# Moving one batch's product with M ahead of the group's M^3 products

**Trace summary.** One profiled execution on the slowest core, in us unless ns is written; L12 is line 12 of the kernel. 1 busy time (PEld: TensorE's weight loads), 2 busy tenths in 40 slices (PEclk: granted clock), 3 DMA queues, 4 the chain that ended last, 5 costly groups with the idle time before them and its releaser, 6 DMA issues.

```text
span 428.2 us, 6512 instructions
## 1 busy us (share of the span) xinstructions
PE 399.0 (93%) x2015; PEld 345.9 (81%) x2015; DVE 247.9 (58%) x846; ACT 188.1 (44%) x494; POOL 133.5 (31%) x140
## 2 busy tenths in 40 slices
PE   4999999999999999997999999979999999999760
PEld 3779887759888898995888999967898999977760
DVE  5775263453235856682276666651557666828994
ACT  1633322244225545446235446462255555435754
POOL 1122202005521432355313253255113322740451
PEclk9999999998999999998999999998999999999986
DMA  6400101001100010223000102220000000010011
GB/s 222 143 2 1 51 0 50 2 2 47 51 0 2 0 53 0 75 73 101 0 0 0 50 0 73 73 90 11 0 0 0 1 24 24 2 51 0 2 50 49
DMA packets 15509, 14.71 MB, mean 34 GB/s; under 512 B 1380, under 2 KB 10852, under 8 KB 15480
## 3 DMA queue, kind: packets, MB, share of 16 engines
q1 hardware_dynamic: 15192, 14.33, 10.7%
q10 hardware_dynamic: 288, 0.07, 0.1%
HBM read 10.20 MB, written 4.19 MB: 34 GB/s over the span
## 4 chain that ended last, share of the span: by engine, by line
PE 83%; DVE 8%; issue 3%; ACT 2%; DMA 2%; POOL 1%; SPq 1%; DVEq 0%; ACTq 0%; POOLq 0%
PE left L248 13%; PE left L249 13%; PE left L250 13%; PE right_pair L248 8%; PE right_pair L249 8%; PE right_pair L250 8%; PE wide L248 3%; PE wide L249 3%; PE wide L250 3%; DVE res L767 2%; DMA x_in<-in_x 2%; PE tail L250 1%; PE tail L249 1%; PE tail L248 1%; PE turn L958 1%
## 5 line engine op out<-in xcount | busy, mean ns | idle before, releaser
L515 POOL TENSOR_TENSOR adapt<-adapt 128x256 f32<-128x256 f32 x28 | 20.8, 742 | 88.6 <-ACT adapt L439 88.3
L693 DVE TENSOR_TENSOR Z<-right_pair,x_in 128x128 f32<-128x128 f32 x64 | 18.6, 290 | 51.2 <-ACT Z L398 51.2
L492 POOL TENSOR_TENSOR y0T_lo<-xt_in,y0T_hi 128x512 fp32r<-128x512 f32 x16 | 21.0, 1310 | 76.7 <-ACT y0T_hi L383 76.7
L396 ACT ACTIVATE Z_hi<-right_pair 128x128 fp32r<-128x128 f32 x64 | 17.4, 272 | 50.9 <-PE right_pair L250 50.9
L485 POOL TENSOR_TENSOR x_lo<-x_in,x_hi 128x512 fp32r<-128x512 f32 x16 | 20.7, 1291 | 56.3 <-ACT x_hi L375 56.3
L409 ACT ACTIVATE sd<-mv,eps_c 128x4 f32<-128x4 f32 x32 | 9.5, 297 | 58.1 <-DVE mv L714 58.1
L248 PE MATMUL left<-Z_hi,A3T_hi 128*128 128x512 f32 x64 | 26.6, 416 | 4.6 <-DVE Z L702 4.6
L439 ACT ACTIVATE adapt<-tail,a 128x256 f32<-128x256 f32 x56 | 23.4, 468 | 13.5 <-PE tail L250 13.5
L702 DVE TENSOR_TENSOR Z<-left,Z 128x512 f32<-128x512 f32 x16 | 10.9, 690 | 31.5 <-PE left L250 25.4
L415 ACT ACTIVATE outb<-res,nb,r 128x128 f32<-128x128 f32 x64 | 26.0, 482 | 5.9 <-DVE nb L730 5.9
L767 DVE SCALAR_TENSOR_TENSOR res<-wide,s,res 128x256 f32<-128x256 f32 x56 | 27.1, 484 | 2.0
(11 more groups left out here) (215 smaller groups left out, 1185.9 us busy)
## 6 DMA issues: line engine op xcount, KB each, us to landing
x_in<-in_x SPq DMA_DIRECT2D x16, 256.0 KB, 2.8
xt_in<-in_xT SPq DMA_DIRECT2D x16, 256.0 KB, 3.3
out<-outb SPq DMA_DIRECT2D x16, 256.0 KB, 2.5
x<-in_adj SPq DMA_DIRECT2D x4, 256.0 KB, 4.1
wp<-in_W SPq DMA_DIRECT2D x1, 192.0 KB, 4.8
wp_more<-in_W SPq DMA_DIRECT2D x1, 128.0 KB, 4.9
wp<-in_W SPq DMA_DIRECT2D x1, 128.0 KB, 6.3
bias_out<-in_bout SPq DMA_DIRECT2D x1, 128.0 KB, 6.1
```

Source lines behind the costliest of these rows:

```text
L396: nc.scalar.activation(Z2[0][:, t, b * D:(b + 1) * D], bank[:, 2 * D:3 * D], ACT.Copy)
L492: nc.gpsimd.tensor_tensor(yT[0][1][:, b % 2, :], xt_in[:, b, :], f32(yT[0][0][:, b % 2, :]), ALU.subtract).then_inc(xts_low, 1)
L515: nc.gpsimd.tensor_tensor(parts[:, 0, :, :], parts[:, 0, :, :], parts[:, 1, :, :], ALU.add).then_inc(adapt_sum, 1)
L693: v.tensor_tensor(Z0[:, t, b, :], bank[:, 0:D], x_in[:, b, t * D:(t + 1) * D], ALU.add).then_inc(inner_base, 1)
```

**Starting point.**

| of the profiled execution | |
|---|---|
| span | 428.2 us (time of the runs: 430.89 us) |
| TensorE matmul busy | 399.0 us, 93% |
| VectorE busy | 247.9 us, 58% |
| ScalarE busy | 188.1 us, 44% |
| GpSimd busy | 133.5 us, 31% |
| chain that ended last | PE 83%, DVE 8%, issue 3%, ACT 2% |
| L248, left <- Z_hi, A3T_hi (x64) | 26.6 us busy, 4.6 us idle before, ended by DVE Z L702 |

**Computes.**

```python
def _L0_gnn_ref(x, adj_mx, alpha_train, w, d, fc_in_w, fc_in_b, vt):
    x0 = x
    h = jnp.einsum('bnd,ed->bne', x, fc_in_w) + fc_in_b
    alph = jax.nn.sigmoid(alpha_train)[:, None]
    w_eff = w * jnp.clip(d, 0.0, 1.0) @ w.T
    dt = 1.0 / 8
    def euler_step(h, _):
        ax = jnp.einsum('nm,bmd->bnd', adj_mx, h)
        f = alph * 0.5 * (ax - h) + h @ w_eff - h + x0
        return (h + dt * f, None)
    h, _ = jax.lax.scan(euler_step, h, None, length=8)
    return h

def _L1_gnn_ref(x, support0, support1, node_vec1, node_vec2, W, b):
    adaptive = softmax(relu(node_vec1 @ node_vec2), axis=1)
    outputs = [x]
    for adj in (support0, support1, adaptive):
        s = jnp.sum(adj, axis=1)[None, :, None]
        outputs += [x * s, x * s * s]
    return jnp.concatenate(outputs, axis=2) @ W + b

x = layernorm(x + _L0_gnn_ref(x, adj, ...))
x = layernorm(x + _L1_gnn_ref(x, adj, adj, ...))
```

**Modification.** In `STEADY`, `("y1", 0)` now stands before `("O1", 0)` and no longer behind `("O1", 3)`. On TensorE the three-matmul product of batch 0 with M comes ahead of the four M^3 Z2 products; on ScalarE and VectorE its drain comes ahead of theirs. The bank that each of these five stages takes and the counts that they wait for follow from the list, so they change with it. No work is added or left out; `FIRST` and `LAST` stay.

```diff
-        STEADY = [("sqrt",), ("splitx", 0), ("O1", 0), ("O1", 1), ("O1", 2), ("O1", 3), ("y1", 0),
+        STEADY = [("sqrt",), ("splitx", 0), ("y1", 0), ("O1", 0), ("O1", 1), ("O1", 2), ("O1", 3),
                   ("y2", 0), ("O2", 0), ("splitxT", 0), ("stat1", 0), ("O2", 1), ("stat1", 1),
```

**Outcome.** Slower: a run takes 5.4% more time than it did.

The changed kernel takes 454.06 us (median of five runs, 451.94 to 454.4) against 430.43 us; the ratio is 1.0541, with a 95% interval of 1.0516 to 1.0566. It is slower by 23.6 us.

The account below looks back on a forecast made before the run. The prediction took TensorE to bound the kernel, busy for 399.0 of 428.2 us. Its terms were 430.9 + 14.8 + 4.1 + 2.5 = 452.3, less 0.5 for later waits, giving 451.8 us, range 447.5 to 455.

Parts of the forecast that it names:

- The product put first has no input yet, and ready work stands behind it: At the steady loop's head, TensorE meets a product whose input is not there; its in-order queue holds ready products behind.
- Second and third head: Loop head, later two iterations: TensorE idle from 190.61 to about 200.3, 9.7 us instead of 2.3; 14.8 more for both.
- First head: Head of the first iteration: M^3 Z2 products start at 105.3, x's low half ready at 109.36; 4.1 us new idle time.
- Clock: Matmuls after a stall take 0.63 us rather than 0.40; 2 us at the first head, 0.5 for the other two.
- Later waits for VectorE and ScalarE: After the stall, these waits may shrink by some tenths, as both engines catch up during it; 0.5 us taken off.
- The way to the other side: Loop head: split ready because ScalarE ran ahead; 4.6 us wait, some 3 us slow matmuls go; about 423; faster 0.01.

**Why the prediction was right, and where it was not.**

The main cause is TensorE standing still at the head of the loop, 4.71, 9.61 and 9.60 us, for the low half of x, an operand of the product with M that now stands first. GpSimd makes this half from the high one, and ScalarE makes the high one only behind eight scalings and a table load. The three waits are 23.9 us, where the kernel before waits 4.6 us at its heads. With the split of x into its halves moved ahead of the loop's turn, and the product with M still first, the kernel took 431.91 us instead of 454.06; with the split moved and the old order it took 430.53 us, against 430.67 us for the kernel before beside it. The prediction named this wait, and its 451.8 us (447.5 to 455) held the 454.06 measured. Step by step:

- **The product put first has no input yet, and ready work stands behind it.** Right. TensorE did nothing from 196.0 to 205.6 us, while the input of the M^3 products was complete at 197.0 us. The Trainium skill, "PSUM — Partial Sum Buffer", section "Engine vs sequencer instructions", says that matmuls start and complete in program order; the trace agrees, with 8.6 us in which the ready products did not pass the waiting one.
- **Second and third head, 9.7 us of idle time in place of 2.3, 14.8 us for the two.** Right: 9.61 and 9.60 in place of 2.31 and 2.25, 14.65 us. The numbers could be read from the trace before because nothing that makes x ready (scaling, table load, split) waits for the products that were passed: ScalarE's scalings at the second head start 2.9 us after TensorE's last R product ends in both traces.
- **First head, 4.1 us.** Undersized: 4.71 us. The prediction took both ends of this wait from the trace before. In the profile after, the R products ahead ended 1.8 us earlier (103.67 us against 105.47), and the low half came only 1.1 us earlier (108.24 us against 109.36), as it waited for GpSimd, which was at its additions to Z until 107.0 us.
- **Clock, 2 us at the first head and 0.5 us for the other two.** Undersized: 3.7 us in place of 2.5, if all that is left of the loop's growth beside the idle time is put down to it; by head 2.3, 1.3 and 0.1 us. After the three stalls some 10, 14 and 9 matmuls ran at the lower clock, about 0.63 us each and 0.43 us apart instead of 0.23, where the kernel before had none at the first head and some 9 at each of the others.
- **Later waits for VectorE and ScalarE shrink by some tenths, 0.5 us off.** Wrong: they stand unchanged, 2.8 us for the mix's result and 1.6 us for the scaled rows. Inside the loop TensorE waited nowhere but at the heads, so there was no later wait to shrink; it has these waits only behind the loop, where the last group is finished, as in the trace before:

```profile
398.72 0.65 PE L958 MATMUL turn<-ident,x 128*128 128x128 f32 x4 [0.72 <-ACT x L415]
...
403.72 0.66 PE L958 MATMUL turn<-ident,x 128*128 128x128 f32 x4 [0.85 <-ACT x L415]
...
411.52 0.66 PE L248 MATMUL wide<-WP_hi,x2T_hi 128*128 128x384 f32 x1 [2.81 <-DVE res L767]
```

- **The way to the other side: if the split were ready when the loop turns, because ScalarE had run ahead, about 423 us.** Not so with the split alone ahead: the kernel then took 431.91 us. The 4.6 us of waiting do not go, they become 6.7 us, because the product with M now holds a PSUM bank, the place of its result, that ScalarE can drain only behind the scaling and the table load. That step asked when the product may start, and not when its bank comes free; the late ScalarE queue stood behind the product as well as in front of it. If all of ScalarE's queue were ahead, the drain would be early too; no run shows that case.

The mis-sized terms of the first head, the clock and the later waits are 0.6 + 1.2 + 0.5 = 2.3 us short together: the forecast added 20.9 us, the loop in the trace grew by 23.1, the median by 23.6. So the main mechanism was right; two smaller terms were sized too low, and a third, the later waits, had nothing to act on.

The profiled execution gained 21.8 us in span, less than the median's 23.6: the loop took 23.1 us more and what follows it 0.6, and what stands ahead of it ended 1.8 us earlier. In the profile before, the R products at 101 to 104 us ran at 0.52 us each, in the profile after at 0.34, which makes 1.6 of these 1.8 us; whether the other executions lack that stays open, as each kernel has one trace.

**What to carry to other kernels.**

Before a product is moved ahead on an in-order engine, read from the trace when each of its inputs lands, and what is in front of that input in the queue of the engine that makes it; what the passed work had been covering is then paid in full, here 7.3 us at a head, plus the clock. Then ask the same of the way out: the bank that it takes must be drained by engines whose queues may be just as late. In this kernel the order that starts with work whose input is long complete left 2.3 us of waiting at a head, the product with M first 9.6 us, and the same with its input made early 3.4 us.

**What the runs showed of the hardware.**

- The load of ScalarE's table at each head takes 1.28 us. At the second head ScalarE goes from the last scaling (ends 202.13 us) over the load (202.15) to the next activation (203.44) in 1.31 us, and at the first head, where the kernel's functions turn from Exp to Sqrt, from 104.15 us over the load (104.17) to 105.47 in 1.32 us. The Trainium skill, "ScalarE: Activation LUTs", section "What ACT_TABLE_LOAD costs", has about 1283 ns for the load, which the trace agrees with, and about 1380 ns more for a drain at every switch to a different set, which these rows do not show: here the switch cost 1.3 us.
- At the turn of the loop VectorE stands still for 3.00 us before its first drain (the kernel before at the second head, rows below; with the product with M third it is 3.07 us at the same place), marked as issue. The M^3 product that it drains had ended over 4 us earlier, at 193.56 us, and TensorE and ScalarE show no such gap at the turn. By these rows this pause, and not the work in VectorE's queue, is why the kernel before waits there: without it the drain would end at about 195.6 us, before TensorE is through with the second product at 196.4. That was argued from the rows and not tried, and where the pause comes from stays open.

```profile
194.76 0.16 DVE L730 SCALAR_TENSOR_TENSOR nb<-mv,r 128x4 f32<-128x4 f32 x1
...
197.93 1.29 DVE L702 TENSOR_TENSOR Z<-left,Z 128x512 f32<-128x512 f32 x2 [3.00 <-issue]
```

- How long the matmuls stay at the lower clock differs between equal stalls: after 9.61 us of idle time some 14 of them, after 9.60 us at the next head some 9, and after 4.71 us at the first head some 10.
